# All 32 images of a two-layer convolution kernel as f16 products, with two staging buffers, and group statistics with an operand in PSUM

**Trace summary.** One profiled execution on the slowest core, in us unless ns is written; L12 is line 12 of the kernel. 1 busy time (PEld: TensorE's weight loads), 2 busy tenths in 40 slices (PEclk: granted clock), 3 DMA queues, 4 the chain that ended last, 5 costly groups with the idle time before them and its releaser, 6 DMA issues.

```text
span 4534.9 us, 131280 instructions
## 1 busy us (share of the span) xinstructions
PE 3567.6 (79%) x49888; PEld 3390.5 (75%) x49888; DVE 3727.3 (82%) x5077; ACT 2464.4 (54%) x4940; POOL 3131.3 (69%) x1207
## 2 busy tenths in 40 slices
PE   0000268998998989899999989899989999999986
PEld 0000168888888888888898888888888888898875
DVE  8999558888888888888888878888888888888883
ACT  0000246666666666666666656566666666666642
POOL 1000298887777878888887878777878787887840
PEclk9999999999999999999999999999999999999998
DMA  9999324776666767677767767666767677767756
GB/s 403 428 428 429 141 69 116 169 169 157 160 156 161 164 162 165 159 165 174 168 161 164 167 152 167 155 161 158 171 153 168 157 168 165 173 154 165 166 133 157
DMA packets 648698, 834.42 MB, mean 184 GB/s; under 512 B 94016, under 2 KB 586272, under 8 KB 623424
## 3 DMA queue, kind: packets, MB, share of 16 engines
q1 hardware_dynamic: 647776, 824.39, 69.5%
q10 hardware_dynamic: 224, 0.70, 0.0%
HBM read 433.69 MB, written 202.46 MB: 140 GB/s over the span
## 4 chain that ended last, share of the span: by engine, by line
PE 50%; DVE 15%; issue 8%; SPq 8%; DMA 4%; ACT 3%; DVEq 0%; POOL 0%; ACTq 0%
PE p L908 26%; PE p L951 18%; SPq L565 5%; PE pt L918 5%; DMA halo_top<-tile_lo 3%; DVE strip L765 2%; DVE columns L812 2%; DVE x1row L756 2%; DMA raw<-in_x_dram 1%; DVE bnp L793 1%; DVE columns L817 1%; DVE columns L810 1%; DVE strip L833 1%; DVE tile_lo L826 1%; ACT raw L625 1%
## 5 line engine op out<-in xcount | busy, mean ns | idle before, releaser
L717 POOL TENSOR_TENSOR band<-mask,wrow 128x1548 f32<-128x1548 f32 x768 | 2458.6, 3208 | 651.8 <-PE p L908 649.7
L908 PE MATMUL p<-x_hi,band 128*128 128x127 f16 (+1 forms) x13824 | 1297.2, 223 | 54.1 <-issue 27.8
L908 PE MATMUL p<-x_lo,band 128*128 128x127 f16 (+1 forms) x6912 | 1229.6, 223 | 0.0
L908 PEld LDWEIGHTS p<-x_hi,band 128*128 128x128 f16 x13824 | 1110.2, 100 | 61.2 <-issue 60.1
L951 PE MATMUL p<-taps_hi,tile_hi 128*128 128x192 f16 (+2 forms) x4224 | 1041.9, 251 | 110.0 <-DMA halo_top<-tile_lo 99.6
L625 ACT ACTIVATE raw<-raw,table 128x128 f32<-128x128 f32 x2304 | 917.3, 481 | 321.3 <-DMA raw<-in_x_dram 320.7
L951 PE MATMUL p<-taps_lo,tile_hi 128*128 128x192 f16 (+2 forms) x4224 | 1039.3, 250 | 0.0
L951 PE MATMUL p<-taps_hi,tile_lo 128*128 128x192 f16 (+2 forms) x4224 | 1001.9, 250 | 0.0
L826 DVE TENSOR_TENSOR tile_lo<-pt,tile_hi 128x512 f16<-128x512 f32 x768 | 514.1, 688 | 501.6 <-ACT tile_hi L653 500.3
L765 DVE STREAM_TRANSPOSE strip<-x1row 128x1024 f32<-128x1024 f32 x384 | 887.8, 2312 | 0.0
L653 ACT ACTIVATE tile_hi<-pt 128x512 f16<-128x512 f32 x768 | 443.7, 590 | 776.3 <-PE pt L918 776.0
(11 more groups left out here) (137 smaller groups left out, 4422.4 us busy)
## 6 DMA issues: line engine op xcount, KB each, us to landing
piece<-in_x_dram SPq DMA_DIRECT2D x96, 2048.0 KB, 21.8
out_dram<-strip SPq DMA_DIRECT2D x384, 512.0 KB, 6.2
raw<-in_x_dram SPq DMA_DIRECT2D x288, 512.0 KB, 6.0
x_full<-in_x_dram SPq DMA_DIRECT2D x96, 512.0 KB, 4.4
halo_bottom<-tile_hi SPq DMA_DIRECT2D x192, 160.0 KB, 2.8
halo_top<-tile_hi SPq DMA_DIRECT2D x192, 160.0 KB, 3.3
halo_bottom<-tile_hi SPq DMA_DIRECT2D x384, 80.0 KB, 3.4
halo_top<-tile_hi SPq DMA_DIRECT2D x384, 80.0 KB, 2.7
```

Source lines behind the costliest of these rows:

```text
L717: nc.gpsimd.tensor_tensor(band_words(q).rearrange("p (n a j) -> p n a j", n=n, j=K0), t["mask0"][:].rearrange("p (a j) -> p a j", j=K0).un ...
L908: ins = nc.tensor.matmul(p0[q % 2][:, b, first:last], band, x[:, image, first + dx - 1:last + dx - 1], start=n == 0, stop=n == len(work) - 1)
```

**Timings so far.**

| what | value |
|---|---|
| time, median of 3 runs | 4542.69 us (4533.51 to 4548.57) |
| profiled execution, its own time | 4536.69 us |
| its span in the trace | 4534.9 us, 131280 instructions |
| granted TensorE clock, mean | 0.959 |
| TensorE matmul busy | 3567.6 us (79%) |
| VectorE busy | 3727.3 us (82%) |
| ScalarE busy | 2464.4 us (54%) |
| GpSimd busy | 3131.3 us (69%) |
| chain that ended last | PE 50%, DVE 15%, issue 8%, sync queue 8%, DMA 4%, ACT 3% |

**Computes.**

```python
# layer 0: 3x3 depthwise, weights per image from a small network on the pooled channels
x = x + _L0_conv_ref(_gn(x), w1, gamma, beta, running_mean, running_var, w2, b2, bias)
# layer 1: 9x9 depthwise, one fixed diffusion kernel per channel
x = x + _L1_conv_ref(_gn(x), diff_metric)

def _dynamic_weight(x, w1, gamma, beta, running_mean, running_var, w2, b2):
    pooled = jnp.mean(x, axis=(2, 3))
    h1 = pooled @ w1.T
    h1 = (h1 - running_mean) * jax.lax.rsqrt(running_var + BN_EPS) * gamma + beta
    h1 = jax.nn.sigmoid(h1)
    wdyn = h1 @ w2.T + b2
    return wdyn.reshape(x.shape[0], DIM, K, K)

def _gn(v, G=32, eps=1e-5):
    g = v.reshape(B_, G, C_ // G, H_, W_)
    m = jnp.mean(g, axis=(2, 3, 4), keepdims=True)
    s = jnp.var(g, axis=(2, 3, 4), keepdims=True)
    return ((g - m) / jnp.sqrt(s + eps)).reshape(v.shape)
```

**Patch.** Images 24 to 31 are handled as the others: a fourth pair of `x_hi` and `x_lo`, three f16 matmuls in place of one f32 matmul, and no `x_full`. All four chunks pass through the two staging buffers, each load waits for the low part made two chunks earlier, and the loads, scalings and low parts stand in new places of the steps. The weights of all 32 images are split in a high and a low f16 part. In the group statistics each vector operation that had all its tensor operands in SBUF gets one in PSUM (`spread`, `spot`), or takes columns as scalars.

```diff
@@ -83,7 +83,7 @@
 
 TABLES = 3
 
-SPLIT = 3
+SPLIT = 4
 SW = 2.0 ** 16
 
 
@@ -380,7 +380,6 @@
         return ctx.enter_context(nc.sbuf_tensor(name, shape, dt))
 
     raw = [sb(f"raw{i}", [H, XB, W]) for i in range(2)]
-    x_full = sb("x_full", [H, XB, W])
     x_hi = [sb(f"x_hi{k}", [H, XB, W], F16) for k in range(SPLIT)]
     x_lo = [sb(f"x_lo{k}", [H, XB, W], F16) for k in range(SPLIT)]
     band0 = [sb(f"band0_{i}", [H, QB * K0, W0, 2], F16) for i in range(2)]
@@ -403,11 +402,10 @@
     taps_hi = [sb(f"taps_hi{i}", [H, OC, PITCH], F16) for i in range(2)]
     taps_lo = [sb(f"taps_lo{i}", [H, OC, PITCH], F16) for i in range(2)]
     bnp = sb("bnp", [H, GC * SUBS, 6])
-    columns = sb("columns", [H, 13])
-    names = ("msum", "vsum", "gm", "vare", "sd", "rs", "s1", "s2", "s3")
-    col = {n: columns[:, i:i + 1] for i, n in enumerate(names)}
-    scale = [columns[:, 9 + i:10 + i] for i in range(2)]
-    offset = [columns[:, 11 + i:12 + i] for i in range(2)]
+    columns = sb("columns", [H, 10])
+    col = {n: columns[:, i:i + 1] for i, n in enumerate(("msum", "vsum", "gm", "vare", "sd", "rs"))}
+    scale = [columns[:, 6 + i:7 + i] for i in range(2)]
+    offset = [columns[:, 8 + i:9 + i] for i in range(2)]
 
     def psum(name, shape):
         return ctx.enter_context(nc.psum_tensor(name, shape, F32))
@@ -417,13 +415,13 @@
     p1 = [psum(f"p1_{i}", [H, BC, TR]) for i in range(2)]
     pw = psum("pw", [H, BANK])
     pst = psum("pst", [H, BANK])
+    spot = {n: pst[:, 2 + i:3 + i] for i, n in enumerate(("s2", "s3"))}
+    spread = pst[:, 8:8 + 2 * GC * SUBS].rearrange("p (n s) -> p n s", s=2)
 
     raw_loaded = [sem(f"raw_loaded{i}") for i in range(2)]
-    full_loaded = sem("full_loaded")
     table_in = [sem(f"table_in{i}") for i in range(2)]
     hidden_in = [sem(f"hidden_in{i}") for i in range(2)]
     raw_scaled = sem("raw_scaled")
-    full_scaled = sem("full_scaled")
     x_high = sem("x_high")
     x_low = [sem(f"x_low{k}") for k in range(SPLIT)]
     wrow_parts = sem("wrow_parts")
@@ -529,12 +527,8 @@
 
         def load(v, k):
             src = d["x_rows"][bass.ds(v.u, 1), :, XB * k:XB * (k + 1), :].rearrange("a h b w -> h (a b) w")
-            if k < SPLIT:
-                need(sp, x_low[(k + 1) % SPLIT], v.u + (k == SPLIT - 1))
-                sp.dma_start(raw[v.stage(k)][:], src).then_inc(raw_loaded[v.stage(k)], 16)
-            else:
-                need(sp, conv0_quad, QUADS * v.u)
-                sp.dma_start(x_full[:], src).then_inc(full_loaded, 16)
+            need(sp, x_low[(k - 2) % SPLIT], v.u + (k >= 2))
+            sp.dma_start(raw[v.stage(k)][:], src).then_inc(raw_loaded[v.stage(k)], 16)
 
         def load_tables(v):
             need(sp, evac0_done, QUADS * GC * (v.group - 1))
@@ -584,26 +578,26 @@
         def step(turn, j):
             a, n, w, o = Unit(turn, j), Unit(turn, j + 1), Unit(turn, j + 5), Unit(turn, j + 6)
             b = Unit(turn, j - 1)
-            if w.real:
-                load(w, 3)
-            if o.real:
-                if o.c == 0:
-                    load_tables(o)
-                load(o, 0)
+            if o.real and o.c == 0:
+                load_tables(o)
             if a.real:
                 halo_copies(a, 1)
             if o.real:
-                load(o, 1)
+                load(o, 0)
             if a.real:
                 halo_copies(a, 2)
             if n.real:
                 load_taps(n)
+            if o.real:
+                load(o, 1)
             if b.real:
                 store(b)
             if o.real:
                 load(o, 2)
             if n.real:
                 halo_copies(n, 0)
+            if o.real:
+                load(o, 3)
 
         units(sp, step)
         store(Unit(TURNS - 1, LOOP - 1))
@@ -614,17 +608,14 @@
     def _(act):
 
         def scale_x(v, k):
-            if k < SPLIT:
-                need(act, raw_loaded[v.stage(k)], 16 * (v.stage_turn(k) + 1))
-            else:
-                need(act, full_loaded, 16 * (v.u + 1))
-            x, done = (raw[v.stage(k)], raw_scaled) if k < SPLIT else (x_full, full_scaled)
+            need(act, raw_loaded[v.stage(k)], 16 * (v.stage_turn(k) + 1))
+            x = raw[v.stage(k)]
             need(act, table_in[v.gslot], 32 * (v.turn + 1))
             for i in range(XB):
                 b = XB * k + i
                 ins = nc.scalar.activation(x[:, i, :], x[:, i, :], ACT.Identity,
                                            bias=table[v.gslot][:, 1, b:b + 1], scale=table[v.gslot][:, 0, b:b + 1])
-            ins.then_inc(done, 1)
+            ins.then_inc(raw_scaled, 1)
 
         def high_x(v, k):
             need(act, raw_scaled, SPLIT * v.u + k + 1)
@@ -662,25 +653,24 @@
             a, n, w, o = Unit(turn, j), Unit(turn, j + 1), Unit(turn, j + 5), Unit(turn, j + 6)
             if a.real:
                 pair(a, 4, a)
-            if a.real:
                 for k in (6, 7):
                     high(a, k)
-            if o.real:
-                scale_x(o, 0)
-                high_x(o, 0)
+            if w.real:
+                scale_x(w, 3)
+                high_x(w, 3)
             if n.real:
                 if j % GC == GC - 1:
                     root(n)
                 normalise(n, 0)
                 normalise(n, 1)
             if o.real:
-                scale_x(o, 1)
+                scale_x(o, 0)
+                high_x(o, 0)
             if n.real:
                 pair(n, 0, n)
             if o.real:
+                scale_x(o, 1)
                 high_x(o, 1)
-            if w.real:
-                scale_x(w, 3)
             if n.real:
                 pair(n, 2, n)
             if o.real:
@@ -725,12 +715,12 @@
             for q in range(QUADS):
                 if w.real:
                     band(w, q)
-                if q == 0 and w.real:
-                    low_x(w, 2)
+                if q in (0, 3) and w.real:
+                    low_x(w, 2 + q // 3)
                 if q == 2 and o.real:
                     mix(o)
-                if q in (3, 6) and o.real:
-                    low_x(o, q // 3 - 1)
+                if q in (5, 7) and o.real:
+                    low_x(o, (q - 5) // 2)
 
         units(pool, step)
 
@@ -739,13 +729,10 @@
         def copy_wrow(v):
             need(dve, taps0_ready, v.u + 1)
             need(dve, band0_built, QUADS * (v.u - 1))
-            packed = SPLIT * XB * K0 * K0
-            hi, lo = (wrow[v.slot][:, 0:packed, part] for part in (HI, LO))
-            words = wrow[v.slot][:].rearrange("p n t -> p (n t)").bitcast(F32)
-            dve.tensor_copy(hi, pw[:, 0:packed]).then_inc(wrow_parts, 1)
-            dve.tensor_copy(words[:, packed:], pw[:, packed:B * K0 * K0]).then_inc(wrow_parts, 1)
-            need(dve, wrow_parts, 2 * (v.u + 1))
-            dve.tensor_tensor(lo, pw[:, 0:packed], hi, ALU.subtract).then_inc(wrow_copied, 1)
+            hi, lo = (wrow[v.slot][:, :, part] for part in (HI, LO))
+            dve.tensor_copy(hi, pw[:, 0:B * K0 * K0]).then_inc(wrow_parts, 1)
+            need(dve, wrow_parts, v.u + 1)
+            dve.tensor_tensor(lo, pw[:, 0:B * K0 * K0], hi, ALU.subtract).then_inc(wrow_copied, 1)
 
         def evac0(v, q):
             need(dve, conv0_quad, QUADS * v.u + q + 1)
@@ -782,23 +769,25 @@
 
 
         def local_var(v):
-            base = 3 * v.group
+            base = 4 * v.group
             need(dve, mean_ready, v.group + 1)
             need(dve, scales_ready, v.group)
             dve.tensor_copy(col["gm"][:], pst[:, 0:1]).then_inc(mean_chain, 1)
             need(dve, mean_chain, base + 1)
             means = bnp[:, :, 1:6:3]
-            dve.tensor_scalar(means, means, col["gm"][:, 0:1], None, ALU.subtract).then_inc(mean_chain, 1)
+            dve.tensor_scalar(spread, means, col["gm"][:, 0:1], None, ALU.subtract).then_inc(mean_chain, 1)
             need(dve, mean_chain, base + 2)
-            dve.tensor_tensor(means, means, means, ALU.mult).then_inc(mean_chain, 1)
+            dve.tensor_copy(means, spread).then_inc(mean_chain, 1)
             need(dve, mean_chain, base + 3)
-            dve.scalar_tensor_tensor(means, bnp[:, :, 2:6:3], 2.0 / BANK, means, ALU.mult, ALU.add).then_inc(var_sum, 1)
+            dve.tensor_tensor(spread, spread, means, ALU.mult).then_inc(mean_chain, 1)
+            need(dve, mean_chain, base + 4)
+            dve.scalar_tensor_tensor(spread, bnp[:, :, 2:6:3], 2.0 / BANK, spread, ALU.mult, ALU.add).then_inc(var_sum, 1)
             need(dve, var_sum, v.group + 1)
-            dve.tensor_reduce(col["vsum"][:], means, AX.XY, ALU.add).then_inc(var_local, 1)
+            dve.tensor_reduce(col["vsum"][:], spread, AX.XY, ALU.add).then_inc(var_local, 1)
 
 
         def scales(v, part):
-            base = 5 * v.group
+            base = 4 * v.group
             if part == 0:
                 need(dve, var_ready, v.group + 1)
```

(26 more changed lines are left out.)

**Effect.** New time over old: 0.9425, so faster.

| kernel | median us | range us | ratio to before, 95% interval |
|---|---|---|---|
| before | 4545.63 | 4533.51 to 4549.96 | 1 |
| the change | 4284.24 | 4273.96 to 4287.40 | 0.9425 (0.940 to 0.945) |

The change is 261 us faster. The profiled execution after took 4273.96 us, its span is 4272.2 us. The first lines are part 1 and part 4 of the page after: busy time and share of each engine, then the chain that ended last.

A forecast was written before the change was run, and what follows sets the result against it. TensorE was taken to hold the pace, with GpSimd close behind. From 4543 us, less 142 (f16 quads) and 128 (statistics), plus 24 (busier GpSimd), came 4297 us, range 4180 to 4420.

The forecast's parts named there:

- 142 us to the f16 products: On TensorE, two quads per channel change from f32 (2.76 us) to f16 (2.02 us): 2 x 0.74 x 96 = 142 us less.
- 128 us to the statistics: In the group statistics, an operand in PSUM ends VectorE's waits; 4 us gained per group, 128 us for 32 groups.
- 24 us off for a busier GpSimd: GpSimd gets a fourth low part, 206 us added, and is over 90% busy; charged 0.25 us per channel, 24 us.
- VectorE waiting for the running GpSimd operation: In the group statistics, the estimated reading of the 3119 ns one-column multiply; an operand in PSUM should end the wait.
- a part of one wait of TensorE: TensorE's wait for the first normalised tiles, 5.3 us per group, of which 4 us was counted as gained.
- TensorE has few waits that could swallow a saving: In the steady stretch TensorE holds the pace, so few waits there could swallow the 142 us from shorter quads.
- The rival of the forecast: Staging buffers go twice per channel; a late load holds up halo copies or low part: about 4700 us; slower 0.07.

**Why the prediction's total was right and its sum was not.**

The forecast was 4297 us and the time is 4284 us. That they agree is luck: the two main terms were both wrong, in opposite directions. The forecast gave 142 us to the f16 products and 128 us to the statistics, and took 24 us off for a busier GpSimd. Measured one at a time, the new statistics alone took the kernel before to 4264 us (ratio 0.9327, some 300 us less), and the f16 products alone made it 0.65% slower (4595 us, ratio 1.0065). **The main cause of the outcome is the statistics change alone.** The f16 products on top of it took 20 us of its gain back by the times, and 45 us by the ratios to before (0.9327 alone, 0.9425 for the whole change).

**The statistics: mechanism right, size under half.** The forecast read the 3119 ns multiply of one column as VectorE waiting for the running GpSimd operation. The trace of the kernel before shows it on the clock. VectorE's timeline, then GpSimd's (start us, duration us):

```profile
2498.57 2.79 DVE L810 TENSOR_TENSOR columns<-columns 128x1 f32<-128x1 f32 x1
2501.39 3.11 DVE L812 TENSOR_TENSOR columns<-columns 128x1 f32<-128x1 f32 x1
2504.54 0.15 DVE L814 TENSOR_SCALAR columns<-columns 128x1 f32<-128x1 f32 x1
2504.82 0.16 DVE L817 TENSOR_TENSOR columns<-columns 128x1 f32<-128x1 f32 x1
```

```profile
2498.15 6.33 POOL L717 TENSOR_TENSOR band<-mask,wrow 128x1548 f32<-128x1548 f32 x2
2512.88 3.21 POOL L717 TENSOR_TENSOR band<-mask,wrow 128x1548 f32<-128x1548 f32 x1 [8.39 <-PE p L908]
```

Two bands run back to back from 2498.15 to 2504.48. The first multiply ends at 2501.36, about where the first band ends (its mean is 3.2 us), the second at 2504.50, where the second band does. With GpSimd idle the third, of the same form, takes 0.16 us. Over 32 groups the line L812 runs from 159 to 3141 ns with a median of 3120, and a band takes 3208. With an operand in PSUM, or with columns as scalars, the same steps take 0.17 to 0.29 us, while the band stays at 3212 ns. The Trainium skill ("SBUF — State Buffer", section "Who interferes with whom") says that a VectorE instruction with two SBUF inputs and a GpSimd instruction that reads SBUF share one port pair, held for the whole instruction, and that one with at most one SBUF input outside the two-port modes isn't affected. The trace agrees for the two-input steps that lost one SBUF input to PSUM (2117 to 224 ns) or to scalar columns (3119 to 281 ns). The reciprocal and the sum of the means, which have one input and stayed in SBUF, took 173 and 217 ns before and 172 and 218 ns after. One step with two inputs in SBUF, the last of the scale's chain, took 158 to 160 ns in all 32 groups of before; it starts right behind the multiply that waited, and why it never waits itself was not tested.

The term was too small, and the traces show where. The forecast took a part of one wait of TensorE, 4 us per group; what there was:
- The slow operations stand in chains. In the scale's chain the means of the six steps were 173, 1863, 3119, 153, 1593 and 159 ns, 7.1 us in all; after it is 1.0 us. The variance's chain fell from 4.7 to 1.3 us. Together that is 9.4 us per group, 301 us in 32 groups; VectorE's busy time fell by 288 us, and with the statistics changed alone by 290 us.
- TensorE waited twice per group: 5.3 us for the normalised tile, and 35.3 / 17 = 2.1 us at the variance's matmul. The second was left out. Both went to zero, 7.4 us x 32 = 236 us. This is what the shorter chains of the first point are worth to TensorE, and not a gain beside them.
- A stall costs clock as well. TensorE in the kernel before (window, length, busy us and records, granted clock):

```profile
2500.50:2506.20 5.70, 0.00 (x0) 0.73 1.08 232
2506.20:2508.60 2.40, 2.35 (x13) 0.50 1.00 218
2508.60:2510.60 2.00, 2.00 (x28) 0.67 0.73 139
2510.60:2512.60 2.00, 2.00 (x42) 1.00 0.83 233
```

After 5.7 us without a matmul the clock is 0.50 (1.2 GHz of 2.4), then 0.67 on average, then full: eight transposes took 1.96 us, and eight in the kernel with the statistics alone 1.04 us. With the stalls gone, the granted clock in 1500 to 3500 us is 0.99 and not 0.96. TensorE's busy time per channel fell from 1815 / 49.6 = 36.6 us to 1914 / 53.4 = 35.8 with the same matmuls, 0.8 x 96 = about 75 us. An estimate for TensorE is thus 236 + 75 = 311 us; 302 us were measured.

**The f16 products: work right, gain zero.** The step that failed is that TensorE has few waits that could swallow a saving. It did hold the pace (in the kernel with the statistics alone it was busy for 1914 of 2000 us), but waits grew where there had been few. The quads, the matmuls of four images, did become 0.74 us shorter: TensorE's work per channel fell by 1.3 us against the kernel with the statistics alone (35.8 to 1846 / 53.5 = 34.5). Its idle time rose from 1.6 to 2.9 us per channel, by the same amount, so the channel stayed at 37.4 us. The same stretch of the kernel with the statistics alone, then of the change (us, then busy us and records of TensorE, its weight loads, VectorE, ScalarE and GpSimd, and the granted clock):

```profile
1500.00:3500.00 2000.00, 1913.71 (x27720) 1829.84 (x27718) 1633.17 (x2310) 1363.03 (x2735) 1732.97 (x641) 0.99 0.76 176
1500.00:3500.00 2000.00, 1846.23 (x29010) 1758.90 (x29009) 1635.24 (x2259) 1421.77 (x2789) 1840.77 (x696) 0.99 0.70 175
```

The waits that grew are those for the halo copies, the edges of the normalised tiles that DMA copies for the 9x9 matmuls (49.5 to 88.7 us in 2000), for VectorE's evictions (5.2 to 29.6) and those without a releaser, once per turn of the loop (21.2 to 32.1). With the quads of images 24 to 31 shorter TensorE comes sooner to the first 9x9 bank of the next channel, and the path to it (transpose, ScalarE's high tile, VectorE's low tile, halo copies) didn't get shorter by as much. The place of the waits shows it: 71.6 of the 88.7 us are ahead of the first bank of a channel, where before the change there were none and with the statistics alone 2.1 us. In one such case after the change VectorE's low tile ends at 2539.72, SyncE issues the six copies from 2539.75 to 2544.54, and TensorE goes on at 2548.71. With idle matmuls that put TensorE's time back the halo wait fell to 47.4 us.

With that path cut short (no halo copies of the low tile, and those of the high tile not waiting for it), the f16 kernel fell by 82 us to 4202 and the one with the statistics alone by 30 us to 4234, so that f16 came out 32 us ahead: shown, the halo path hides part of the saving. Another part sits in GpSimd behind it: with the fourth low part cut to an eighth as well the time was 4139 us, 63 us less, while the same cut by itself gave next to nothing (4285 us). Two limits stood side by side, and relieving one shows only as far as the other. Even then the f16 kernel is 96 us ahead of the one with the statistics alone and the short path, and not 142: in 2000 us it waits 45.4 us for VectorE's evictions where that one waits 25.1, and 37.5 us with no releaser where that one waits 17.7. What makes these two waits longer was not tested. Leaving out three quarters of the output stores, which delay a staging load, gave 13 us by the times and 30 us by the ratios.

The changed kernel with TensorE's time put back took 4373 us, 109 us more than the one with the statistics alone. 26 us are TensorE's busy time (3513.0 against 3487.2). The rest is waiting. An estimate, from the waits per channel x 96 (51.8 channels in 2000 us against 53.4), puts it mainly in the same two: about 67 us for the evictions and about 40 us with no releaser, less 18 us for a wait for `strip` that is gone.

**The charge of 24 us for a busier GpSimd** was of the right kind and too small: most of GpSimd's fourth low part was worth 63 us once the halo path was short. The rival of the forecast was that a late load of a staging buffer holds up the halo copies or the low part, loses 4.5 us per channel and brings the time to 4700 us. The f16 part alone did give nothing, but a late load was not shown as the reason: with three quarters of the stores left out ScalarE's wait for the loads fell from 136.4 to 44.5 us, and TensorE's halo wait only from 88.7 to 80.3 us.

**What to carry to other kernels.**

When a change has two parts, a total that comes true proves neither: time them one at a time. An operation on one column that lasts microseconds, where its like takes 0.16 us, was a wait in disguise here; look what the engine beside it does at its end, add up the whole chain of such operations, and add the lower clock after the stall. Here three engines were over 80% busy, and a saving on the first was worth only what the others' paths left; so read how long the path to the next matmul is that doesn't shrink.

**What the runs showed of the hardware that was not expected.**

- An f32 matmul of 128 x 128 by 128 columns cost more than three f16 ones with their weight loads: 2.76 us for 12 against 2.02 us for 36.
- Of VectorE's operations with a single SBUF tensor operand, the one over 128 x 48 elements was long too (L791, 1210 ns on average in 1500 to 3500 us, 259 to 2529 over all groups), and with its result in PSUM it takes 289 ns.
- TensorE stood idle ahead of a transpose with nothing in the profile that it waits for, 9 times in 2000 us, as often as the loop of six channels turns (53.5 / 6): 2.4 us each with the statistics alone, 3.6 us after the change. That the loop's end is the reason was not tested.
